# Three fills in a kernel's preparation: where the blank expert rows are sent, who clears the query frame, and which key rows are set

## The chip, the cores and the metric

The program runs on one core of a Trainium2 chip. The metric is the device time of one execution in microseconds (us). Five engines work side by side: TensorE (PE in the rows, PEld for its weight loads), VectorE (DVE), ScalarE (ACT), GpSimd (POOL) and SyncE (SP), which here only issues DMAs. An engine name with a q behind it (SPq, ACTq) is that engine's issue of DMAs.

## The reference, cut to what matters

Two layers, each an attention and a feed-forward part added to the residual stream. The change touches only the preparation of layer 0: layer norm, the products for query, key and value, the router of the experts.

```
xn = layernorm(x)                              # x: 8 batches x 512 tokens x 128
q, k, v = xn @ Wq.T + bq, xn @ Wk.T + bk, xn @ Wv.T + bv      # 16 heads of 8
attn = softmax(q k.T / sqrt(128)) v
xf = rmsnorm(xn) * ln_w
logits = xf @ Wg + bg                          # 8 experts, the top 2 are taken
ffn = sum over the 2 chosen experts of weight * (silu(xf W1a + b1a) * (xf W1b + b1b)) W2 + b2
x = x + attn @ Wo.T + bo + ffn                 # then layer 1
```

## The kernel before, in words

The program is a row of stages with a barrier between them: the preparation `prep`, the attention of layer 0, the experts, and layer 1. A stage ends when every engine has come to its end. Each engine has its own instruction list in program order, and semaphores tie the lists together.

In `prep` the 8 batches go through a pipeline of steps, one batch of 512 tokens a step (`step(c, p, ...)`; c is the batch, p = c % 2 one of two buffers). For each batch VectorE centres and scales the tokens (`norm`, L354 to L368), TensorE transposes them and makes the products q, k, v and the router's logits, and ScalarE moves them out of PSUM. Queries and keys are then cut into three bf16 parts each, whose sum is the fp32 value: ScalarE casts (L287, L290), GpSimd subtracts for the queries (L330, L333) and VectorE for the keys. SyncE writes the parts to the DRAM scratch `qscr` and `kscr` (L246).

Before that come statistics: VectorE takes the moments (L343), first of batch 0, then of batches 1 to 7, and GpSimd makes the two scales of each token (`scales`: L307 to L312) in three calls: batch 0, batches 1 and 2, batches 3 to 7. The third call stands in GpSimd's list at the head of step 1, so behind step 0's subtractions.

Four more things are prepared. `xs` in DRAM, from which the experts later read their rows, is filled with blank rows by one DMA from DRAM to DRAM (L251), 96 rows of 16192 fp32. `QZ` is the query frame in SBUF, [128, 2, 8, 2, 512] bf16: zeros, into which the attention's loads write some rows; its half 0 is loaded for batch 0 already in `prep` (`load_qk`, 12 DMAs for queries, L174, and 6 for keys, L179). `KS` is the key frame: of its 128 rows 96 are loaded, and 3 rows behind them (`MROWS`) must hold ones. `VA`, the frame of the values, is cleared and given ones by ScalarE at its end (L294, L296).

The weights and constants are 14 loads issued by ScalarE, the last of them `every` and `slot0`. PE's first transpose, ScalarE's first step and VectorE's step wait for all 14 (`s_w`).

One reuse matters. A batch's parts lie in one of two buffers, so ScalarE may fill the buffer of batch c only when the writes of batch c - 2 to DRAM have landed (`s_scr`):

```
if late:
    act.wait_ge(s_scr[p], turn() * WRITES)
```

For batch 4 that means all writes of batches 0 and 2. SyncE issues batch 0's and 1's writes, then `load_qk` of batch 0, and then the writes of batch 2 and on.

Of the kernel before, what the change touches and what calls it, by code (L numbers as in the profile page):

```python
# [9 lines left out]
B, T, F, H, D = 8, 512, 128, 16, 8  # L10
# [12 lines left out]
KROWS = SLOTS * D  # L23
# [46 lines left out]
def build(nc, a, out):  # L70
# [33 lines left out]
    with ctx:  # L104
# [77 lines left out]
        def prep(v_all, xf_tok, lg, QZ, KS, VA, s_qk):  # L182
# [4 lines left out]
            with stage() as (st, sem):  # L187
# [28 lines left out]
                         (slot0, a["slot0"].to_broadcast([P, NS]))]  # L216

                s_w, s_x, s_hn, s_one = sem("weights_loaded"), [sem("first_x_loaded"), sem("x_loaded")], sem("half_neg_set"), sem("ones_set")
                s_frame, s_vframe = sem("frames_set"), sem("value_frame_zero")
                s_st, s_sm, s_var, s_ps = sem("stats_ready"), sem("small_step"), sem("var_ready"), sem("pool_step")  # L220
                s_rstd, s_rms = sem("rstd_ready"), sem("rms_ready")
                s_xc, s_xn, s_xf, s_tn, s_tf = sem("centred"), sem("xn_ready"), sem("xf_ready"), sem("xn_transposed"), sem("xf_transposed")
# [11 lines left out]
                with nc.Block() as block:  # L234
                    @block.sync
                    def _(sp):
                        for c in range(B):
                            sp.dma_start(x_tok[:, c * TT:(c + 1) * TT, :],
                                         a["x"][c].rearrange("(i p) f -> p i f", p=P)).then_inc(s_x[min(c, 1)], 16)

                        def step(c, p, turn, edge):
                            for n, (scr, s_3) in enumerate(((qscr, s_q3), (kscr, s_k3))):
                                sp.wait_ge(s_3, c + 1)
                                dst = scr[bass.ds(c, 1)].rearrange("b h (s d) x t -> h (b d x) s t", d=D)
                                for hp in range(2):
                                    sp.dma_start(dst[hp], part[hp * 64:hp * 64 + 64, p, n, :, :]).then_inc(s_scr[p], 16)  # L246
                            if edge == 1:
                                sp.wait_ge(s_scr[0], WRITES)
                                sp.wait_ge(s_frame, 3)
                                load_qk(sp, QZ, KS, s_qk, 0, 0, (0, 1))  # L250
                        sp.dma_start(xs, a["blank"]).then_inc(s_cleared, 16)  # L251
                        pipelined(sp, B, 2, 2, 0, step)
                        for p in range(2):
                            sp.wait_ge(s_scr[p], WRITES * B // 2)
                        sp.wait_ge(s_cleared, 16)

                    @block.scalar
                    def _(act):
                        for dst, src in loads:
                            act.dma_start(dst[:, :], src).then_inc(s_w, 16)  # L260
                        act.wait_ge(s_one, 1)

                        def zero(dst, done):
                            nc.scalar.mul(dst, unit_col[:, :].to_broadcast([P, dst.shape[1]]), 0.0).then_inc(done, 1)
                        zero(QZ[:, 1].rearrange("p a s t -> p (a s t)"), s_frame)
                        act.wait_ge(s_w, 16 * len(loads))

                        def step(c, p, turn, edge):
                            late = edge is None or edge >= 2
                            act.wait_ge(s_tn, c + 1)  # L270
                            if late:
                                act.wait_ge(s_v, c - 1)
                            nc.scalar.copy(xnT[:, p, :], ps[:, 0, :]).then_inc(s_xnT, 1)
                            act.wait_ge(s_tf, c + 1)
                            if late:
                                act.wait_ge(s_lg, c - 1)
                            nc.scalar.mul(xfT[:, p, :], ps[:, 1, :], lnw[:, 0:1]).then_inc(s_xfT, 1)
                            if late:
                                act.wait_ge(s_scr[p], turn() * WRITES)
                            for n, (s_in, s_32, s_1, s_3) in enumerate(((s_q, s_q32, s_q1, s_q3), (s_k, s_k32, s_k1, s_k3))):  # L280
                                act.wait_ge(s_in, c + 1)
                                if late:
                                    act.wait_ge(s_3, c - 1)
                                nc.scalar.activation(qk32[:, p, n, :], ps[:, 2 + n, :], ACT.Identity,
                                                     bias=bqk[:, n:n + 1]).then_inc(s_32, 1)
                                act.wait_ge(s_32, c + 1)
                                nc.scalar.copy(part[:, p, n, 0, :], qk32[:, p, n, :]).then_inc(s_1, 1)  # L287
                            for n, (s_r, s_2) in enumerate(((s_qr, s_q2), (s_kr, s_k2))):
                                act.wait_ge(s_r, c + 1)
                                nc.scalar.copy(part[:, p, n, 1, :], qkr[:, n, :]).then_inc(s_2, 1)  # L290
                        pipelined(act, B, 2, 2, 2, step)
                        act.wait_ge(s_gap, 1)
                        nc.scalar.activation(ew[:, 6, :], ew[:, 5, :], ACT.Exp).then_inc(s_gexp, 1)
                        zero(VA[:, :, :, :].rearrange("p a b c -> p (a b c)"), s_vframe)  # L294
                        act.wait_ge(s_vframe, 1)
                        nc.scalar.mul(VA[:, :, :, 17:18].rearrange("p a b c -> p a (b c)"),  # L296
                                      unit_col[:, :].unsqueeze(2).to_broadcast([P, 2, TT * H]), 1.0).then_inc(s_frame, 1)

                    @block.gpsimd
                    def _(pool):  # L300
                        nc.gpsimd.memset(unit_col[:, :], 1.0).then_inc(s_one, 1)
                        nc.gpsimd.memset(half_neg, -0.5).then_inc(s_hn, 1)
                        link = Chain(pool, s_ps)

                        def scales(n, at):
                            pool.wait_ge(s_var, min(n, 2))
                            nc.gpsimd.tensor_tensor(rstd[:, at], var_eps[:, at], half_neg[:, at], ALU.pow).then_inc(s_rstd, 1)  # L307
                            pool.wait_ge(s_rstd, n)
                            link(nc.gpsimd.tensor_tensor(ms_a[:, at], rstd[:, at], rstd[:, at], ALU.mult))
                            link(nc.gpsimd.tensor_tensor(ms_b[:, at], ms_a[:, at], var[:, at], ALU.mult))  # L310
                            link(nc.gpsimd.tensor_scalar(ms_a[:, at], ms_b[:, at], RMS_EPS, None, ALU.add))
                            nc.gpsimd.tensor_tensor(rms[:, at], ms_a[:, at], half_neg[:, at], ALU.pow).then_inc(s_rms, 1)  # L312
                        pool.wait_ge(s_hn, 1)
                        scales(1, slice(0, TT))
                        nc.gpsimd.memset(KS[:, :, :, :], 1.0).then_inc(s_frame, 1)
                        nc.gpsimd.memset(QZ[:, 0, :, :, :], 0.0).then_inc(s_frame, 1)
                        scales(2, slice(TT, 3 * TT))

                        def step(c, p, turn, edge):
                            if edge == 1:  # L320
                                scales(3, slice(3 * TT, NT))
                            pool.wait_ge(s_rms, 3 if edge is None or edge >= 3 else (edge + 3) // 2)
                            pool.wait_ge(s_xn, c + 1)
                            nc.gpsimd.tensor_tensor(xf_tok[:, span(c, TT), 0:F], xnS[:, p, :, :],
                                                    rms[:, span(c, TT)].unsqueeze(2).to_broadcast([P, TT, F]),
                                                    ALU.mult).then_inc(s_rows, 1)
                            pool.wait_ge(s_q1, c + 1)
                            if edge is None or edge >= 1:
                                pool.wait_ge(s_q3, c)
                            nc.gpsimd.tensor_tensor(qkr[:, 0, :], qk32[:, p, 0, :], part[:, p, 0, 0, :],  # L330
                                                    ALU.subtract).then_inc(s_qr, 1)
                            pool.wait_ge(s_q2, c + 1)
                            nc.gpsimd.tensor_tensor(part[:, p, 0, 2, :], qkr[:, 0, :], part[:, p, 0, 1, :],  # L333
                                                    ALU.subtract).then_inc(s_q3, 1)
                        pipelined(pool, B, 2, 2, 2, step)
                        pool.wait_ge(s_rows, B)

                    @block.vector
# [1419 lines left out]
```

## Time and profile before

| | |
|---|---|
| median of three runs | 1183.87 us (1183.62 to 1184.92) |
| the profiled execution | 1183.37 us, of which the span of the trace is 1181.6 us |
| preparation in the trace | 0 to about 117 us |
| TensorE, VectorE, ScalarE, GpSimd busy | 81%, 73%, 60%, 56% of the span |
| mean granted clock of TensorE | 0.93 of full |

Busy shares are means over stages with different limits. For a change in the preparation only its first 120 us count: which engine waits for what there, and what is last at the barrier to the attention. Times in the rows count from the start of the span.

### The profile page before, as it was taken

To read this page: it belongs to the slowest core of one execution; us is meant where nothing else is said; L and a number is where in the kernel's file an instruction comes from. 1 tells how busy PE (TensorE), PEld (TensorE's weight loads), DVE (VectorE), ACT (ScalarE), POOL (GpSimd) and SP (SyncE) were. 2 spreads that over 40 slices of the span, in tenths; PEclk is the share of its full clock that TensorE was granted. 3 is DMA by queue.
4 is the path that set the end of the run, shared out by engine and by line. 5 is a ranking of instruction groups with operands and counts; after the bars stand their busy time and mean duration, and the time that the engine had idled before them with its cause. 6 is when DMAs were issued, how large, how long until landed. Compare 5 with 4: busy or idle time off the path is not lost. (4 is left out here: it accounts for less than half of the span.)

```text
span 1181.6 us, 17326 instructions
## 1 busy us (share of the span) xinstructions
PE 962.7 (81%) x4773; PEld 540.6 (46%) x4773; DVE 860.0 (73%) x1402; ACT 707.1 (60%) x1277; POOL 660.8 (56%) x616
## 2 busy tenths in 40 slices
PE   0663899899988999889778899989518999999995
PEld 0442122223232322223256677767305676667774
DVE  5467777777777777777267777777328999999993
ACT  2454166666666666666666767767315776676652
POOL 7642133333334331111247777777556999999995
PEclk9876599999999999999979999999759999999996
DMA  9253030302122120300054444343151110110000
GB/s 298 61 127 80 24 69 20 71 22 63 33 50 41 44 55 14 53 2 2 2 152 123 131 135 130 108 129 95 36 69 18 24 27 6 27 19 9 5 10 14
DMA packets 78177, 70.84 MB, mean 60 GB/s; under 512 B 14329, under 2 KB 68860, under 8 KB 77244
## 3 DMA queue, kind: packets, MB, share of 16 engines
q1 hardware_dynamic: 62652, 54.97, 18.1%
q0 software_dynamic: 13440, 14.56, 5.6%
q10 hardware_dynamic: 2016, 0.50, 0.2%
q8 instruction: 30, 0.49, 0.2%
q14 instruction: 39, 0.32, 0.1%
HBM read 50.86 MB, written 24.96 MB: 64 GB/s over the span
## 5 line engine op out<-in xcount | busy, mean ns | idle before, releaser
L739 DVE TENSOR_REDUCE mx_a<-ps 128x1 f32<-128x512 f32 x512 | 323.6, 682 | 111.2 <-PE ps L816 111.1
L681 ACT ACTIVATE PR_a<-ps 128x512 f32<-128x512 f32 x512 | 269.8, 602 | 94.6 <-PE ps L836 86.8
L836 PE MATMUL ps<-QZ,KS 99*128 99x512 bf16 x512 | 195.8, 388 | 39.2 <-ACT PR_a L681 38.6
L816 PE MATMUL ps<-KS,QZ 96*128 96x512 bf16 x512 | 204.4, 402 | 17.0 <-DMA bo_a<-in_bo 12.5
L156 POOL TENSOR_TENSOR mrow_a<-nm_a,unit_col 16x128 bf16<-16x128 f32 x32 | 12.4, 388 | 286.7 <-ACT nm_a L687 286.7
L1326 POOL TENSOR_TENSOR pv<-ex,qkv 128x2048 f32<-128x2048 f32 x32 | 150.7, 4710 | 11.6 <-ACT ex L1565 11.6
L848 PE MATMUL ps<-PR_a,VA 128*32 128x512 f32 x1024 | 139.2, 616 | 0.7 <-ACT PR_a L681 0.7
L816 PEld LDWEIGHTS ps<-KS,QZ 96*128 96x128 bf16 x512 | 50.5, 99 | 180.0 <-DVE mx_a L739 105.7
L979 POOL TENSOR_TENSOR w_lo_e<-raw_e,w_hi_e 128x512 fp32r<-128x512 f32 x69 | 89.2, 1307 | 65.1 <-ACT w_hi_e L1007 64.8
L1647 PE MATMUL ps<-prod,ident 128*128 128x256 f32 x512 | 114.2, 381 | 8.2 <-issue 7.6
L985 POOL DMA_INDIRECT ytok<-yt_e,dest_e x92 | 94.3, 1025 | 31.4 <-issue 24.0
L1647 PEld LDWEIGHTS ps<-prod,ident 128*128 128x128 f32 x512 | 96.0, 190 | 24.2 <-issue 11.6
L836 PEld LDWEIGHTS ps<-QZ,KS 99*128 99x128 bf16 x512 | 50.1, 99 | 102.9 <-ACT PR_a L681 64.5
L1123 PE MATMUL ps<-x_hi_e,w_hi_e 128*128 128x512 f32 x184 | 80.0, 435 | 19.3 <-DVE h_e L1073 19.3
L1445 DVE TENSOR_REDUCE o<-pv 128x128 f32<-128x2048 f32 x32 | 72.3, 2258 | 12.7 <-POOL pv L1326 12.7
L1073 DVE SCALAR_TENSOR_TENSOR h_e<-ps,bias_e,act_a_e 128x512 f32<-128x512 f32 x92 | 68.5, 745 | 15.4 <-ACT act_a_e L1025 13.6
L1046 ACT CAST h_hi_e<-h_e 128x512 fp32r<-128x512 f32 x92 | 57.0, 620 | 36.6 <-DVE h_e L1073 36.6
L1110 DVE TENSOR_TENSOR h_lo_e<-h_e,h_hi_e 128x512 fp32r<-128x512 f32 x92 | 73.7, 802 | 0.1
L1125 PE MATMUL ps<-x_hi_e,w_lo_e 128*128 128x512 f32 x184 | 73.4, 399 | 0.0
L1124 PE MATMUL ps<-x_lo_e,w_hi_e 128*128 128x512 f32 x184 | 73.1, 397 | 0.0
L651 POOL DMA_INDIRECT xs<-xf_tok,place x64 | 62.7, 979 | 16.4 <-issue 16.4
L161 DVE TENSOR_TENSOR prod<-ps,qkv 128x1792 f32<-128x1792 f32 x32 | 63.1, 2012 | 5.3 <-ACT qkv L1544 5.3
(236 smaller groups left out, 1783.8 us busy)
## 6 DMA issues: line engine op xcount, KB each, us to landing
QZ<-qscr SPq DMA_DIRECT2D x96, 64.0 KB
xs<-in_blank SPq DMA_DIRECT2D x1, 6072.0 KB, 23.0
xt_e<-xs SPq DMA_DIRECT2D x23, 264.0 KB, 3.9
raw_e<-in_W1a SPq DMA_DIRECT2D x23, 256.0 KB, 2.8
raw_e<-in_W1b SPq DMA_DIRECT2D x23, 256.0 KB, 3.3
raw_e<-in_W SPq DMA_DIRECT2D x23, 256.0 KB, 3.6
x_tok<-ytok POOLq DMA_DIRECT2D x16, 256.0 KB, 4.8
qscr<-part_p SPq DMA_DIRECT2D x16, 192.0 KB, 2.8
```

The source lines that it names most:

```text
L681: nc.scalar.activation(PR[:, u % 2, j, :], ps[:, pos % 3, :], ACT.Exp, scale=scale).then_inc(s_pr, 1)
L739: nc.vector.reduce_max(mx[:, g % 2, col:col + 1], ps[:, max_bank(g, u, i), :], AX.X).then_inc(s_mxr, 1)
L816: nc.tensor.matmul(ps[:, max_bank(g, u, i), :], q[:, qt * P:(qt + 1) * P], kk, start=True, stop=True).then_inc(s_mxp, 1)
L836: nc.tensor.matmul(ps[:, pos % 3, :], k[:, kt * P:(kt + 1) * P], q, start=True, stop=True).then_inc(s_sc, 1)
L848: last = nc.tensor.matmul(ps[32 * j:32 * j + 32, AVB, :], VA[:, p, kt * H + 4 * j + g, at:at + 32], PR[:, u % 2, j, :], start=(g % 2 == 0 ...
L979: nc.gpsimd.tensor_tensor(w_lo[s % NB][:, n, :], raw[s % 2][:, n, :], w_hi[s % NB][:, n, :].bitcast(FP32), ALU.subtract).then_inc(s_wlo, 1)
L985: nc.gpsimd.indirect_dma_start(out=ytok[:, :], out_offset=bass.IndirectOffsetOnAxis(ap=dest[:, s % 4, i:i + 1], axis=0), in_=yt[:, s % 2, ...
L1110: nc.vector.tensor_tensor(h_lo[:, ft, :], h32[:, ft % 2, :], h_hi[:, ft, :].bitcast(FP32), ALU.subtract).then_inc(s_lo, 1)
L1123: nc.tensor.matmul(out, hi, m_hi, start=start, stop=False)
L1125: return nc.tensor.matmul(out, lo, m_hi, start=False, stop=stop)
L1326: nc.gpsimd.tensor_tensor(pv[:, k, :].rearrange("p (h d g) -> p h d g", d=D, g=H), ex[:, j % 2, k, :].rearrange("p (h g) -> p h g", g=H).u ...
L1647: last = nc.tensor.matmul(ps[:, SC, k * HH:(k + 1) * HH], ident[:, :], prod[:, j % 2, k, d * HH:(d + 1) * HH], start=d == 0, stop=d == D - 1)
```

## The change

Three edits in `prep`, and nothing outside it. The DMA of the blank rows goes from SyncE's list behind the loads of `x` to the place behind `load_qk` of batch 0, inside step 1. Half 0 of the query frame is now cleared by ScalarE at its start, where half 1 was cleared before, with a semaphore of its own (`s_zero`), and half 1 at ScalarE's very end. GpSimd's two memsets behind its first call of `scales` are gone; a memset of the three key rows alone stands at GpSimd's end, behind its last batch.

```diff
-                s_frame, s_vframe = sem("frames_set"), sem("value_frame_zero")
+                s_zero, s_frame, s_vframe = sem("query_frame_zero"), sem("frames_set"), sem("value_frame_zero")
...
                                 sp.wait_ge(s_scr[0], WRITES)
-                                sp.wait_ge(s_frame, 3)
+                                sp.wait_ge(s_zero, 1)
                                 load_qk(sp, QZ, KS, s_qk, 0, 0, (0, 1))
-                        sp.dma_start(xs, a["blank"]).then_inc(s_cleared, 16)
+                                sp.dma_start(xs, a["blank"]).then_inc(s_cleared, 16)
                         pipelined(sp, B, 2, 2, 0, step)
...
-                        zero(QZ[:, 1].rearrange("p a s t -> p (a s t)"), s_frame)
+                        zero(QZ[:, 0].rearrange("p a s t -> p (a s t)"), s_zero)
                         act.wait_ge(s_w, 16 * len(loads))
...
                                       unit_col[:, :].unsqueeze(2).to_broadcast([P, 2, TT * H]), 1.0).then_inc(s_frame, 1)
+                        zero(QZ[:, 1].rearrange("p a s t -> p (a s t)"), s_frame)
...
                         scales(1, slice(0, TT))
-                        nc.gpsimd.memset(KS[:, :, :, :], 1.0).then_inc(s_frame, 1)
-                        nc.gpsimd.memset(QZ[:, 0, :, :, :], 0.0).then_inc(s_frame, 1)
                         scales(2, slice(TT, 3 * TT))
...
                         pipelined(pool, B, 2, 2, 2, step)
+                        pool.wait_ge(s_q3, B)
+                        nc.gpsimd.memset(KS[2 * KROWS:2 * KROWS + MROWS, :, :, :], 1.0).then_inc(s_frame, 1)
                         pool.wait_ge(s_rows, B)
```

SyncE's list at the start of the program, before and after in one (rows with a minus stand only before, with a plus only after; the numbers behind a name are the tile's shape, x12 is twelve of them in a row):

```order
@@ -1,5 +1,4 @@
 L235 UNCONDITIONAL_BRANCH
 L238 DMA x_tok<-in_x 128x4x128 x8
-L251 DMA xs<-in_blank 96x16192
 L246 DMA qscr<-part_p 64x3x512 x2
 L246 DMA kscr<-part_p 64x3x512 x2
@@ -13,4 +12,5 @@
 L179 DMA KS<-kscr 16x4096
 L179 DMA KS<-kscr 8x4096
+L251 DMA xs<-in_blank 96x16192
 L45 UNCONDITIONAL_BRANCH
 L45 ISA
```

The blank rows left the place ahead of the first writes of parts and now stand between the last key load of batch 0 and the loop that writes the parts of batch 2.

GpSimd's list from the last instruction of its first `scales` on, before (L307 to L312 are one call of `scales`):

```order
L312 TENSOR_TENSOR small_p<-small_p 128x4
L315 MEMSET KS 128x8192
L316 MEMSET QZ 128x8192
L307 TENSOR_TENSOR small_p<-small_p 128x8
L309 TENSOR_TENSOR small_p<-small_p 128x8
```

And the end of its list in this stage, after the change (every line has moved by one or more):

```order
L323 TENSOR_TENSOR xf_tok<-xnS_p,small_p 128x4x128
L329 TENSOR_TENSOR qkr_p<-qk_p,part_p 128x512
L332 TENSOR_TENSOR part_p<-qkr_p,part_p 128x512
L336 MEMSET KS 3x8192
L234 UNCONDITIONAL_BRANCH
```

The two large memsets between the first and the second `scales` are gone, and one over 3 partitions with the same 8192 elements a partition follows the last subtraction.

ScalarE's last instructions of the stage, after the change:

```order
L290 CAST part_p<-qkr_p 128x512 x2
L293 ACTIVATE ew_p<-ew_p 128x32
L264 ACTIVATE VA<-unit_col 128x5248
L296 ACTIVATE VA<-unit_col 128x128
L264 ACTIVATE QZ<-unit_col 128x8192
L234 UNCONDITIONAL_BRANCH
```

The clearing of `QZ` at the end is new there; the one at ScalarE's start stays, with the other half as its target.

## Rows read from the trace of the kernel before

**Rows 1.** Waits of 0 to 120 us: engine, line, what for; us in total, times, longest.
```profile
PE ps L481 <- DMA slot_p<-in_slot: 31.2, 1, 31.2
...
POOL qkr_p L330 <- ACT part_p L287: 23.8, 7, 10.2
...
ACT qk_p L284 <- DMA kscr<-part_p: 8.0, 1, 8.0
```

**Rows 2.** Timeline of 17 to 40 us, DVE and POOL: start, length, instruction [idle before].
```profile
17.76 6.92 POOL L316 MEMSET QZ<- 128x8192 bf16 x1
...
21.47 0.21 DVE L74 TENSOR_TENSOR small_p<-stats_p 128x28 f32<-128x28 f32 x1
21.71 3.00 DVE L75 TENSOR_SCALAR small_p<-small_p 128x28 f32<-128x28 f32 x1
...
25.68 0.18 DVE L80 TENSOR_SCALAR small_p<-small_p 128x28 f32<-128x28 f32 x1
...
28.77 1.67 POOL L312 TENSOR_TENSOR small_p<-small_p 128x8 f32<-128x8 f32 x1
30.41 1.04 POOL L324 TENSOR_TENSOR xf_tok<-xnS_p,small_p 128x512 f32<-128x512 f32 x1
...
36.55 1.16 POOL L330 TENSOR_TENSOR qkr_p<-qk_p,part_p 128x512 f32<-128x512 f32 x1 [5.10 <-ACT part_p L287]
...
39.56 3.98 POOL L307 TENSOR_TENSOR small_p<-small_p 128x20 f32<-128x20 f32 x1
```

**Rows 3.** Timeline of SyncE's issues, 0 to 73 us: start, length of issuing, DMAs.
```profile
0.75 7.21 SPq L238 DMA_DIRECT2D x_tok<-in_x  x8
8.00 0.63 SPq L251 DMA_DIRECT2D xs<-in_blank  x1
...
55.30 8.75 SPq L174 DMA_DIRECT2D QZ<-qscr  x12
64.09 2.68 SPq L179 DMA_DIRECT2D KS<-kscr  x6
67.16 1.56 SPq L246 DMA_DIRECT2D qscr<-part_p  x2
68.83 1.30 SPq L246 DMA_DIRECT2D kscr<-part_p  x2
```

**Rows 4.** DMA issues of 0 to 130 us: KB each, median us from issue to landing.
```profile
xs<-in_blank SPq DMA_DIRECT2D x1, 6072.0 KB, 23.0
...
wq_p<-in_WqT ACTq DMA_DIRECT2D x1, 64.0 KB, 3.3
...
every_p<-in_every ACTq DMA_DIRECT2D x1, 64.0 KB, 17.3
```

**Rows 5.** Timeline: VectorE after the last load of `x`, ScalarE at batch 4.
```profile
13.13 1.04 DVE L343 BATCH_NORM_STATS2 stats_p<-x_tok  x4 [1.39 <-DMA x_tok<-in_x]
...
75.77 0.69 ACT L284 ACTIVATE qk_p<-ps,bqk_p 128x512 f32<-128x512 f32 x1 [7.99 <-DMA kscr<-part_p]
```

**Rows 6.** Busy time by stretch: length; PE, PEld, DVE, ACT, POOL; PEclk, DMA share, GB/s.
```profile
68.00:76.00 8.00, 6.80 (x28) 4.75 (x26) 2.35 (x4) 0.23 (x1) 0.00 (x0) 0.67 0.90 235
...
76.00:101.00 25.00, 16.17 (x76) 10.79 (x76) 15.01 (x22) 17.92 (x30) 14.64 (x11) 0.79 0.39 103
```

**Rows 7.** Timeline: ScalarE's clearing at the start, and the end of the preparation.
```profile
10.45 7.03 ACT L264 ACTIVATE QZ<-unit_col 128x8192 bf16<-128x8192 f32 x1
...
98.79 1.51 POOL L333 TENSOR_TENSOR part_p<-qkr_p,part_p 128x512 bf16<-128x512 f32 x1 [1.02 <-ACT part_p L290]
...
106.02 0.23 ACT L293 ACTIVATE ew_p<-ew_p 128x32 f32<-128x32 f32 x1 [6.08 <-DVE ew_p L430]
...
106.28 0.18 DVE L433 TENSOR_SCALAR ew_p<-ew_p 128x32 f32<-128x32 f32 x1
...
110.74 0.43 ACT L296 ACTIVATE VA<-unit_col 128x128 f32<-128x128 f32 x1
...
116.36 0.18 DVE L468 TENSOR_SCALAR slot_key<-of_slot_p 128x23 f32<-128x23 f32 x1
```

## The prediction, made before the changed kernel was run

> **What bounds the kernel now.** The change lies in the preparation, so I read its first 120 us: the list of waits, the timeline of GpSimd and VectorE where the memsets stand, SyncE's list of issues with the times to landing, and the timeline of the end.
>
> The waits [rows 1] show three that matter. TensorE does nothing until 31.2 us, when the last small load, `slot_p`, lands. GpSimd waits 23.8 us in all for ScalarE's casts in front of L330. And ScalarE waits 8.0 us, once, for writes to `kscr`.
>
> The first wait comes from the blank rows. SyncE issues them at 8.00 [rows 3] and they land 23.0 later, at 31.0 [rows 4]. `slot_p` lands with them. A load of 64 KB from ScalarE's queue took 3.3 us ahead of them (`wq_p`) and 17.3 among them (`every_p`) [rows 4]. So while this DMA of 6072 KB moves, what is issued behind it waits, even from another queue.
>
> The timeline [rows 2] shows the second part of the front. VectorE's L75 takes 3.00 us where L80, an operation of the same kind and size, takes 0.18. It starts inside GpSimd's memset of `QZ` (17.76 to 24.68) and ends 0.03 behind it. The second `scales` waits for this chain and ends at 30.44. L324 follows, and then GpSimd stands 5.10 us until the cast of batch 0, which is late because TensorE began at 31.2. The third `scales` (L307, 39.56) sits behind that, and the batches from 1 on wait for it.
>
> The third wait is the buffer of batch 4: at 75.77 ScalarE goes on, after 7.99 us for the DMA of `kscr` [rows 5]. SyncE issued batch 2's writes only at 67.16 to 70.13, behind 18 loads of batch 0 that take it from 55.30 to 66.77 [rows 3]. From 68 to 76 us ScalarE is busy 0.23 us, GpSimd not at all, while the DMA engines are at 0.90 [rows 6]: this stretch is bound by the queue.
>
> **The change part by part.** The sum is made against the profiled execution, 1183.37 us, which is 0.50 below the median of the three runs.
>
> *Memsets out of GpSimd's front.* L75 falls from 3.00 to L80's 0.18: 2.82 us earlier. `scales` itself loses nothing, since its start waits for VectorE. The Trainium skill, "SBUF — State Buffer", section "Who interferes with whom", says that `tensor_scalar` in a two-port mode and GpSimd lock each other out for a whole instruction; L75's end at the memset's end agrees.
>
> *Blank rows out of the front.* All weights then land well before 17.48, where ScalarE ends its clearing of `QZ` [rows 7] (same length as before, other half). From TensorE's first transpose (31.2) to the cast that lets L330 start (36.55) it was 5.4 us, so that cast is there by about 22.9. L330 can start once L324 is done, at 31.45 - 2.82 = 28.6. GpSimd's wait of 5.10 is gone as well, and both add up: 2.82 + 5.10 = 7.9 us earlier. The third `scales` starts at 31.6 in place of 39.56, and batches 1 to 3 follow 7.9 earlier. Bounds: 2.82, if the cast were still late; 9.3, if the last of `x` lands earlier and VectorE's idle 1.39 [rows 5] goes too. I take 7.9, since seven batches of `x` are already ahead of the blank rows in the queue, and 22.9 leaves nearly 6 us of slack.
>
> *Blank rows in their new place.* SyncE ends the key loads at 66.77 - 7.9 = 58.9 and issues the blank rows there, 0.63 us. The next entries in the same queue are batch 2's writes. Those let ScalarE into batch 4. What the blank rows take in the queue is read from the front: the last of `x` landed at 13.13 [rows 5], the blank rows, next in the queue, at 31.0: 17.9 us. Nothing covers it: in the row of 68 to 76 us all engines but TensorE already have next to nothing to do, and what TensorE does there is ahead of ScalarE's wait. So ScalarE goes on at 75.77 - 7.9 + 17.9 = 85.8, **10.0 us later** than before. Behind it stand both query and key casts of batch 4, then GpSimd, VectorE, SyncE and all batches to 7. The clock adds nothing: it is 0.67 of full in the stretch of the old wait and 0.79 behind it [rows 6], so TensorE comes back from an idle stretch in either kernel. Bounds of the 17.9: 14.0, which `every_p` lost (17.3 - 3.3), and 23.0, the whole time from issue to landing. I take the one read in the same queue.
>
> Here a page speaks. The Trainium skill, "DMA: Bandwidth & Descriptors", section "Queues, rings and completion order", says that an engine consumes a queue's descriptors in ring order, and that their completion need not be in order. The first half agrees with `x` landing 17.9 before the blank rows; the second is taken up as a rival.
>
> *Clearing of half 1 at ScalarE's end.* ScalarE's L296 ends at 111.17 [rows 7]. Another 7.03 us bring it to 118.2. VectorE's last instruction, which closed the stage, ends at 116.54. So ScalarE is now last at the barrier, by **1.7 us**. ScalarE is idle for 6.08 us ahead of L293, but the clearing is not put there. Bounds: 0, if something else holds the barrier, and 1.7 plus what delays L293.
>
> *Key rows at GpSimd's end.* The memset has 8192 elements a partition, over 3 partitions. No row has such a one; below, next to nothing, above, the 6.92 us of 128 partitions. I take 6.92. It starts behind the last L333, at 100.3, and ends at 107.2. VectorE's router chain runs beside it; its L433, a `tensor_scalar` at 106.28, may be held to 107.2, 0.9 us. VectorE then ends by 117.5, still ahead of ScalarE: no cost. If the chain's other operations were held too, the cost is a rival. L74, a `tensor_tensor` inside the `QZ` memset, took 0.21 [rows 2], so I do not expect that.
>
> *The wait for `s_zero`* in place of three frames costs nothing: it is set at 17.5, SyncE comes to it near 47.
>
> Sum: -7.9 + 17.9 + 1.7 = +11.7, so 1183.37 + 11.7 = **1195.1 us**. The attention, the experts and layer 1 start later and are otherwise untouched.
>
> **The rivals.**
>
> *The small writes pass the blank rows.* If batch 2's writes complete without waiting, the batch-4 stall keeps its length, and the gain at the front stays: -7.9 + 1.7 = -6.2, 1177.2 us. It decides as soon as the blank rows cost the writes less than 6.2 us. The page's rule on completion out of order would allow it. By the rows it would need two DMAs of one queue to go side by side at full size; `every_p`, 64 KB and from another queue, lost 14.0 us. Chance 0.10.
>
> *A partial delay.* If the writes lose between 4 and 8.5 us, front gain and new wait cancel: within 2.4 us of before. The same rows speak against it, and no row shows so small a loss. Chance 0.04.
>
> *GpSimd's last memset holds up the router chain.* If VectorE's reductions and its operations with two inputs were held until 107.2, the chain from 100.8 on and L293 with it come 6.4 us later, and with it ScalarE's clearing: 1195.1 + 6.4 = 1201.5. Against it L74's 0.21; no row shows a reduction beside a memset. Chance 0.06.
>
> **How the numbers follow.** The forecast has 0.80, the rivals 0.10, 0.04 and 0.06. The bounds of the queue's price give 1191.2 (14.0) to 1200.2 (23.0), those of the front 1193.7 (9.3) to 1200.2 (2.82), and no cost at the barrier 1193.4. Two low ends together come to 1189. The range 1189 to 1201 takes these in and leaves the rivals out at both ends, nearly 0.2. What counts as no change is 0.2%, some 2.4 us, about what a measurement of this kernel can tell. Faster 0.10, within it 0.04, slower 0.86.
>
> **What the profile after would show.** Right: L75 near 0.2; TensorE's first transposes at 13 to 18 us; the third `scales` near 31.6; the blank rows issued near 59 with some 21 to 23 us to landing; ScalarE's wait at batch 4 for the DMA some 18 us longer and ending near 86; ScalarE's clearing as the last thing before the attention. Wrong: that wait ending near 68 (the writes pass), L330 still waiting for casts of batch 0 (no gain in front), or L419 and what follows stretched to the end of the memset. The forecast fails most of all if the queue is not what lets batch 4 go on.

## The result, and the profile after

The changed kernel takes 1194.66 us in the median of four runs (1192.39 to 1197.14), the kernel before 1183.74 (1182.70 to 1184.92). The ratio is 1.0092, with a 95% interval from 1.0069 to 1.0116: slower by about 11 us. The profiled execution is the longest of the four, 1197.14 us with a span of 1195.3.

First the waits of the first 120 us, as in [rows 1]: engine, line, what for; us in total, times, longest.

```profile
POOL qkr_p L329 <- ACT part_p L287: 38.5, 6, 28.3
...
ACT qk_p L284 <- DMA kscr<-part_p: 26.1, 1, 26.1
...
PE ps L482 <- DMA slot_p<-in_slot: 13.3, 1, 13.3
```

TensorE now starts at 13.3 us in place of 31.2. But ScalarE's one wait for the DMA of `kscr` went from 8.0 to 26.1 us, and GpSimd's longest wait for a cast is now the one behind it.

The front, GpSimd and VectorE, beside [rows 2] (start, length, instruction, idle before it):

```profile
21.88 0.18 DVE L75 TENSOR_SCALAR small_p<-small_p 128x28 f32<-128x28 f32 x1
...
26.12 1.67 POOL L313 TENSOR_TENSOR small_p<-small_p 128x8 f32<-128x8 f32 x1
27.75 1.04 POOL L323 TENSOR_TENSOR xf_tok<-xnS_p,small_p 128x512 f32<-128x512 f32 x1
...
28.75 1.60 POOL L329 TENSOR_TENSOR qkr_p<-qk_p,part_p 128x512 f32<-128x512 f32 x1
...
31.08 1.56 POOL L332 TENSOR_TENSOR part_p<-qkr_p,part_p 128x512 bf16<-128x512 f32 x1 [0.73 <-ACT part_p L290]
...
32.60 3.98 POOL L308 TENSOR_TENSOR small_p<-small_p 128x20 f32<-128x20 f32 x1
```

L75 is back at 0.18, L329 has no idle time in front of it, and the third `scales` starts at 32.60 in place of 39.56: the front gained 6.96 us.

SyncE's issues and ScalarE at batch 4, beside [rows 3, 5]:

```profile
57.25 2.90 SPq L179 DMA_DIRECT2D KS<-kscr  x6
...
60.19 0.58 SPq L251 DMA_DIRECT2D xs<-in_blank  x1
...
61.16 1.55 SPq L246 DMA_DIRECT2D qscr<-part_p  x2
...
62.81 1.30 SPq L246 DMA_DIRECT2D kscr<-part_p  x2
...
64.38 14.61 SPq L246 DMA_DIRECT2D qscr<-part_p  x2
...
86.98 0.69 ACT L284 ACTIVATE qk_p<-ps,bqk_p 128x512 f32<-128x512 f32 x1 [26.10 <-DMA kscr<-part_p]
```

Batch 2's four writes are issued by 64.1, right behind the blank rows, and ScalarE goes on at 86.98. SyncE itself is held while it issues the next two, 14.61 us, but these belong to batch 3, and ScalarE's wait is not for them. The stretch between, by windows (length; PE, PEld, DVE, ACT, POOL; PEclk, DMA share, GB/s), shows that nothing covers it:

```profile
68.00:87.00 19.00, 0.00 (x0) 0.00 (x0) 0.00 (x0) 0.02 (x1) 0.00 (x0) 0.55 0.86 305
```

DMA issues, KB each and us to landing, beside [rows 4]:

```profile
xs<-in_blank SPq DMA_DIRECT2D x1, 6072.0 KB, 24.7
...
every_p<-in_every ACTq DMA_DIRECT2D x1, 64.0 KB, 5.4
```

`every_p` came down from 17.3 to 5.4, and the blank rows took 24.7 in their new place (21 to 23 were forecast): issued at 60.19, they landed at 84.9, and ScalarE went on 2.1 us later.

The end of the preparation, beside [rows 7]:

```profile
112.92 6.92 POOL L336 MEMSET KS<- 3x8192 bf16 x1
...
113.33 0.41 DVE L420 TENSOR_REDUCE ew_p<-lg 128x32 f32<-128x256 f32 x1
...
118.35 0.19 DVE L431 TENSOR_TENSOR ew_p<-ew_p 128x32 f32<-128x32 f32 x1
...
118.83 1.04 DVE L434 TENSOR_SCALAR ew_p<-ew_p 128x32 f32<-128x32 f32 x1
...
123.53 7.02 ACT L264 ACTIVATE QZ<-unit_col 128x8192 bf16<-128x8192 f32 x1
...
129.27 0.18 DVE L469 TENSOR_SCALAR slot_key<-of_slot_p 128x23 f32<-128x23 f32 x1
...
131.41 0.38 SPq L591 DMA_DIRECT2D wo_a<-in_WoT  x1
```

ScalarE's clearing ends at 130.55, VectorE at 129.45. The first DMA of the attention is issued at 131.41; before it was 117.62. That is 13.8 us later, and the spans differ by 13.7, so between these two executions nothing was won or lost behind the barrier.

### The profile page after: what moved, and what is told of

It reads as the page before. It is cut to its first block and busy times, and to the rows that moved or that the text cites. A ratio compares the mean times of both kernels' runs of the same rounds, so it can differ in the third digit from the quotient of the medians.

```text
span 1195.3 us, 17327 instructions
## 1 busy us (share of the span) xinstructions
PE 969.6 (81%) x4773; PEld 546.0 (46%) x4773; DVE 858.8 (72%) x1402; ACT 714.0 (60%) x1278; POOL 654.2 (55%) x615
## 3 DMA queue, kind: packets, MB, share of 16 engines
q1 hardware_dynamic: 62652, 54.97, 18.2%
## 5 line engine op out<-in xcount | busy, mean ns | idle before, releaser
L817 PE MATMUL ps<-KS,QZ 96*128 96x512 bf16 x512 | 204.8, 402 | 18.2 <-DMA bo_a<-in_bo 13.8
L1327 POOL TENSOR_TENSOR pv<-ex,qkv 128x2048 f32<-128x2048 f32 x32 | 150.7, 4710 | 11.8 <-ACT ex L1566 11.7
L980 POOL TENSOR_TENSOR w_lo_e<-raw_e,w_hi_e 128x512 fp32r<-128x512 f32 x69 | 89.1, 1306 | 64.4 <-ACT w_hi_e L1008 64.1
L1648 PEld LDWEIGHTS ps<-prod,ident 128*128 128x128 f32 x512 | 96.2, 190 | 24.1 <-issue 11.6
L1074 DVE SCALAR_TENSOR_TENSOR h_e<-ps,bias_e,act_a_e 128x512 f32<-128x512 f32 x92 | 68.6, 746 | 15.8 <-ACT act_a_e L1026 13.7
## 6 DMA issues: line engine op xcount, KB each, us to landing
xs<-in_blank SPq DMA_DIRECT2D x1, 6072.0 KB, 24.7
```

The costliest lines, as they stand in the source:

```text
L817: nc.tensor.matmul(ps[:, max_bank(g, u, i), :], q[:, qt * P:(qt + 1) * P], kk, start=True, stop=True).then_inc(s_mxp, 1)
L980: nc.gpsimd.tensor_tensor(w_lo[s % NB][:, n, :], raw[s % 2][:, n, :], w_hi[s % NB][:, n, :].bitcast(FP32), ALU.subtract).then_inc(s_wlo, 1)
L1327: nc.gpsimd.tensor_tensor(pv[:, k, :].rearrange("p (h d g) -> p h d g", d=D, g=H), ex[:, j % 2, k, :].rearrange("p (h g) -> p h g", g=H).u ...
L1648: last = nc.tensor.matmul(ps[:, SC, k * HH:(k + 1) * HH], ident[:, :], prod[:, j % 2, k, d * HH:(d + 1) * HH], start=d == 0, stop=d == D - 1)
```

## The experiments

My theory: the loss is the blank rows' 18 us in the DMA engines ahead of batch 2's writes; the front does gain 7, and the clearing at the end costs a little over 1. The rivals: the clearing, the key memset or TensorE's longer idle stretch is the loss; or the blank rows cost by their order in SyncE's queue and not by the engines they take. Three times of each trace tell them apart: the start of the third `scales` (what the front gained), the end of ScalarE's wait at batch 4, and the first DMA of the attention.

| kernel | median us | ratio to before, 95% | third `scales` | batch 4 goes on | attention's first DMA |
|---|---|---|---|---|---|
| before | 1183.74 | | 39.56 | 75.77 | 117.62 |
| the change | 1194.66 | 1.0092 (1.0069 to 1.0116) | 32.60 | 86.98 | 131.41 |
| 1 blank rows first | 1183.36 | 0.9992 (0.9973 to 1.0012) | 39.85 | 75.61 | 117.84 |
| 2 blank rows behind the weights | 1173.26 | 0.9932 (0.9905 to 0.9959) | 32.54 | 68.72 | 110.89 |
| 3 both halves cleared at the start | 1191.46 | 1.0072 (1.0044 to 1.0100) | 32.30 | 84.99 | 128.34 |
| 4 blank rows from GpSimd's queue | 1190.60 | 1.0080 (1.0047 to 1.0113) | 32.10 | 85.89 | 128.02 |
| 5 half of the rows moved | 1182.89 | 0.9992 (0.9967 to 1.0016) | 32.44 | 74.72 | 117.91 |
| 6 all three fills placed anew | 1175.95 | 0.9939 (0.9916 to 0.9961) | 32.65 | 68.55 | 109.51 |
| 7 before, blank rows behind the weights | 1179.58 | 0.9962 (0.9938 to 0.9987) | 35.30 | 71.33 | 113.19 |
| 8 blank rows twice | 1210.68 | 1.0223 (1.0175 to 1.0271) | 32.28 | 104.39 | 146.39 |

Each ratio is to runs of the kernel before that were made together with that kernel's runs; their medians lie between 1183.29 and 1183.83 us, and a ratio need not be the quotient of two medians. The three times are read from one execution of each kernel. What follows the barrier takes between 1057.4 us (experiment 2, 1168.3 - 110.89) and 1064.8 (experiment 3, 1193.1 - 128.34) in these traces, although no kernel differs there. So terms of 1 to 3 us are read at the barrier, not from the medians.

**1. Blank rows first.** The changed kernel, with one edit undone:

```diff
+                        sp.dma_start(xs, a["blank"]).then_inc(s_cleared, 16)
                         pipelined(sp, B, 2, 2, 0, step)
...
-                                sp.dma_start(xs, a["blank"]).then_inc(s_cleared, 16)
```

> The changed kernel with the blank rows alone put back behind the loads of x; everything else of the change stays. Theory (the blank rows' place in the queue is what costs; the front's gain needs both the missing memset and the early weights): L75 stays at 0.18, but TensorE waits until about 31 again, the third scales starts near 39.5 as in the kernel before, and ScalarE gets into batch 4 near 75.8. Left over is the clearing at ScalarE's end, +1.2 to +1.7: 1185.0 us, not clearly apart from the kernel before. Rival (the clearing, the late key memset or the longer idle of TensorE are what cost): it stays above 1189.

Its timeline, TensorE's first transpose, GpSimd's wait for the cast of batch 0 and its third `scales`:

```profile
31.12 1.12 PE L482 MATMUL ps<-ident,xnS_p 128*128 128x128 f32 x4 [31.12 <-DMA slot_p<-in_slot]
...
36.49 1.16 POOL L329 TENSOR_TENSOR qkr_p<-qk_p,part_p 128x512 f32<-128x512 f32 x1 [8.37 <-ACT part_p L287]
...
39.85 3.98 POOL L308 TENSOR_TENSOR small_p<-small_p 128x20 f32<-128x20 f32 x1
```

With this one edit undone the loss is gone. The memset's absence alone gains nothing in front: GpSimd then waits 8.37 us, not 5.10, for the same late cast. At the barrier it is 0.2 us behind the kernel before, not the 1.2 or more expected for the clearing: its batches 4 to 7 took 23.68 us in place of 24.53, a difference that goes with TensorE's clock (see the part on the prediction).

**2. Blank rows behind the weights.** In place of that, SyncE waits for the 14 loads first:

```diff
+                        sp.wait_ge(s_w, 16 * len(loads))
+                        sp.dma_start(xs, a["blank"]).then_inc(s_cleared, 16)
```

> The changed kernel with the blank rows issued behind the loads of x, but only once all weights have landed (near 13.4 us). Theory: the front's gain of 7.0 stays, no blank rows stand ahead of batch 2's writes, ScalarE gets into batch 4 near 68.8 after a wait of 8, and the clearing at the end costs 1.2: 1183.7 - 7.0 + 1.2 = 1178 us (1176.5 to 1179.5). Rival (the loss has another source than the queue): 1189 or more. A second rival (the blank rows, now beside batch 0's writes, hold those up): batch 2 starts late and the gain shrinks to 1181 to 1184.

```profile
68.72 0.69 ACT L285 ACTIVATE qk_p<-ps,bqk_p 128x512 f32<-128x512 f32 x1 [8.39 <-DMA kscr<-part_p]
```

That row is ScalarE at batch 4: the wait is 8.39, close to the 7.99 before, and its end lies 18.26 ahead of the changed kernel's: the price of the blank rows between these two executions. The median is below the range that I gave; at the barrier the gain is 6.7 where I had 5.8 (batches 4 to 7 took 0.9 less than before), and the rest lies behind the barrier, which the edit does not touch.

**3. Both halves cleared at the start.**

```diff
                         zero(QZ[:, 0].rearrange("p a s t -> p (a s t)"), s_zero)
+                        zero(QZ[:, 1].rearrange("p a s t -> p (a s t)"), s_frame)
...
-                        zero(QZ[:, 1].rearrange("p a s t -> p (a s t)"), s_frame)
```

> The changed kernel with both halves of the query frame cleared by ScalarE at its start. Theory: VectorE is last at the barrier again, some 1.1 us earlier than ScalarE's clearing was; batch 0's cast comes near 28, still ahead of the subtraction at 28.75, so the front loses nothing: 1.1 us below the changed kernel in the trace, 1193.5 us by its median. Rival (the clearing ahead of batch 0 makes batch 0's casts late): the third scales starts later than 32.6 and nothing is won. With the changed kernel's runs 5 us apart, the trace's times at the barrier decide, not the median.

The stretch that the clearing sets runs from the router's last difference (L431, from which ScalarE's last work starts) to the attention's first DMA. Its two ends, before:

```profile
105.79 0.19 DVE L430 TENSOR_TENSOR ew_p<-ew_p 128x32 f32<-128x32 f32 x1
...
117.62 0.38 SPq L590 DMA_DIRECT2D wo_a<-in_WoT  x1
```

and in this experiment:

```profile
116.16 0.19 DVE L431 TENSOR_TENSOR ew_p<-ew_p 128x32 f32<-128x32 f32 x1
...
128.34 0.38 SPq L591 DMA_DIRECT2D wo_a<-in_WoT  x1
```

It is 13.06 us in the changed kernel (118.35 to 131.41), 11.83 before and here 12.18. So the clearing at the end cost 0.9 us, and 0.35 remain, the held L434. The front lost nothing: the third `scales` at 32.30.

The attention starts 3.1 us earlier than in the changed kernel, not 0.9, because batch 4 goes on 2.0 earlier, at 84.99, with a front only 0.3 earlier. The edit does not touch the blank rows, so one filling in one place cost 16.3 us here (84.99 - 68.72, against experiment 2) and 18.3 in the changed kernel: single executions differ by that much.

**4. Blank rows from GpSimd's queue.** GpSimd issues them behind batch 3, SyncE no longer:

```diff
+                            if edge == 3:
+                                nc.gpsimd.dma_start(xs, a["blank"]).then_inc(s_cleared, 16)
-                        pipelined(pool, B, 2, 2, 2, step)
+                        pipelined(pool, B, 2, 4, 2, step)
```

> The changed kernel with the blank rows issued by GpSimd behind its last subtraction of batch 3, near 58.6 us, so at about the same time but from another queue. Theory A (the 16 engines are what is taken; the other queue's writes go between the blank rows and are held nearly as long): ScalarE gets into batch 4 between 80 and 88, 1188 to 1196 us. Theory B (what costs is standing behind the blank rows in one queue): it gets in near 69 to 72, 1178 to 1181 us. In between, the two share: the wait's end says by how much.

Its timeline, SyncE's writes of batch 2, GpSimd's issue between them, and ScalarE at batch 4:

```profile
59.41 1.55 SPq L246 DMA_DIRECT2D qscr<-part_p  x2
60.40 0.79 POOL L334 DMA_DIRECT2D xs<-in_blank  x1
61.07 1.30 SPq L246 DMA_DIRECT2D kscr<-part_p  x2
62.64 1.39 SPq L246 DMA_DIRECT2D qscr<-part_p  x2
...
85.89 0.69 ACT L283 ACTIVATE qk_p<-ps,bqk_p 128x512 f32<-128x512 f32 x1 [24.72 <-DMA kscr<-part_p]
```

Another queue, and still 17.2 us later than without (85.89 - 68.72). Theory B falls: standing behind the blank rows in one queue is not what costs. What the two queues share is taken, and the time is the one that theory A gave for the engines; whether it is these or the memory behind them that sets the pace, no run separates. SyncE's own issuing was not held this time: its next two writes, at 62.64, took 1.39. The Trainium skill, "DMA: Bandwidth & Descriptors", section "Issuing engines are not separate DMA queues", says that DMAs started by ScalarE, SyncE or GpSimd all run on the same 16 DMA engines and interleave. The run is in line with the first, and of interleaving it shows little: the write issued 1.0 us ahead of the blank rows landed after 4.6 us, while those of batch 2 issued beside or behind them took 19.4 to 24.1, nearly all of the 24.5 that the blank rows took.

**5. Half of the rows.** One half behind the weights, the other in the changed place:

```diff
-                                sp.dma_start(xs, a["blank"]).then_inc(s_cleared, 16)
+                                sp.dma_start(xs[NS * CH // 2:NS * CH], a["blank"][NS * CH // 2:NS * CH]).then_inc(s_cleared, 16)
+                        sp.wait_ge(s_w, 16 * len(loads))
+                        sp.dma_start(xs[0:NS * CH // 2], a["blank"][0:NS * CH // 2]).then_inc(s_cleared, 16)
```

> The changed kernel with half of the blank rows behind the weights and the other half in the changed place. Theory (what stands ahead in the queue is served first, so the price goes with its bytes): ScalarE gets into batch 4 some 9 us earlier than in the changed kernel, near 78; batches 4 to 7 take nearly as long as before the change; 1194.7 - 9 - 0.5 = 1185 us (1183 to 1187.5). Rival (the price is fixed, by the order of two DMAs or by one wait and not by bytes): the wait ends near 87 or near 69.

ScalarE at batch 4:

```profile
74.72 0.69 ACT L286 ACTIVATE qk_p<-ps,bqk_p 128x512 f32<-128x512 f32 x1 [14.31 <-DMA kscr<-part_p]
```

The median is 0.1 us below the range that I gave, but the wait's end is not where I had it, near 78: half of the rows cost 6.0 us (74.72 - 68.72), not 9. So the price grows with the bytes, but not in proportion.

**8. The rows twice.** The second time into a scratch of the same size:

```diff
                                 sp.dma_start(xs, a["blank"]).then_inc(s_cleared, 16)
+                                sp.dma_start(xs2, a["blank"]).then_inc(s_cleared, 16)
```

> The changed kernel with the blank rows sent twice, one behind the other, the second time into a scratch that nothing reads. Theory (what stands ahead in the queue is served first, 3 us for each row of an engine): ScalarE gets into batch 4 another 17.9 us later, near 105 (103 to 107), 1212 us. Half of the rows had cost 6.0 rather than 9: if the price were below its share throughout, the second time would cost 12 and the wait end near 99. If the writes passed, it would end near 87 as with one.

```profile
64.75 34.61 SPq L247 DMA_DIRECT2D qscr<-part_p  x2
...
104.39 0.69 ACT L286 ACTIVATE qk_p<-ps,bqk_p 128x512 f32<-128x512 f32 x1 [44.33 <-DMA kscr<-part_p]
```

ScalarE goes on 17.4 us after the changed kernel's 86.98. Half, one and two fillings cost 6.0, 16.3 to 18.3 (experiments 3 and 4 and the changed kernel) and 35.7 us. From half to two it is 29.7, so 19.8 for a filling, and the first half costs 3.9 less than its share of that. With half, one and two ScalarE goes on 2.0 to 2.1 us behind the landing of the last blank rows (at 72.8, 84.9 and 102.4, the start of the issue and the time to landing added). Why the first half costs less is not settled.

**7. Only the blank rows, in the kernel before.**

```diff
+                        sp.wait_ge(s_w, 16 * len(loads))
                         sp.dma_start(xs, a["blank"]).then_inc(s_cleared, 16)
```

> The kernel before with one thing changed: the blank rows are issued once all weights have landed (near 13 us), in the same place of the queue; both memsets stay in GpSimd's front. Theory (the two parts of the front's gain are separate, and the memset's 2.8 counts only once the weights are early): L75 stays near 3.0, the second scales ends near 30.4, and L330 follows without its wait of 5.1; beside VectorE's work GpSimd's two subtractions cost 0.85 more, so the third scales starts near 35.4 (39.56 before, 32.5 with both), and the time falls by 4.2: 1179.5 us (1178 to 1181). Rival (nearly all of the gain is the memset's or nearly all is the weights'): the third scales near 39 or near 32.5.

```profile
22.08 2.68 DVE L75 TENSOR_SCALAR small_p<-small_p 128x28 f32<-128x28 f32 x1
...
35.30 3.98 POOL L308 TENSOR_TENSOR small_p<-small_p 128x20 f32<-128x20 f32 x1
```

VectorE's L75 is still held, 2.68 us, and the third `scales` starts 4.26 earlier. With experiment 1: early weights alone gain 4.26, the memset's absence alone nothing, both 6.9 to 7.5.

**6. All three fills placed anew.** Experiments 2 and 3 together, and the key frame set where GpSimd stands idle:

```diff
                         scales(1, slice(0, TT))
+                        nc.gpsimd.memset(KS[:, :, :, :], 1.0).then_inc(s_frame, 1)
...
-                        pool.wait_ge(s_q3, B)
-                        nc.gpsimd.memset(KS[2 * KROWS:2 * KROWS + MROWS, :, :, :], 1.0).then_inc(s_frame, 1)
```

> Each of the three fills where the trace has room for it: blank rows once the weights have landed, both halves of the query frame cleared by ScalarE at its start, and the key frame (whole, as before) set by GpSimd between its first and second scales, where it stands idle 12.4 us. Theory: the front's gain of 7.0 stays, L75 at 0.18 since the memset ends near 18, nothing at the barrier but VectorE, no operation of the router chain held (1.04 down to 0.18): 1183.7 - 7.0 = 1176.7 us (1175.5 to 1178.5). Rival: the clearing of both halves makes batch 0 late, and the gain falls below 5 us.

Its end:

```profile
97.67 0.19 DVE L431 TENSOR_TENSOR ew_p<-ew_p 128x32 f32<-128x32 f32 x1
...
98.15 0.18 DVE L434 TENSOR_SCALAR ew_p<-ew_p 128x32 f32<-128x32 f32 x1
...
109.51 0.38 SPq L591 DMA_DIRECT2D wo_a<-in_WoT  x1
```

L434 is at 0.18, the stretch from L431 to the attention's first DMA is 11.84, as before, and the attention starts 8.1 us earlier than before the change and 1.4 earlier than in experiment 2. It beats the kernel before (0.9939); by the medians it cannot be told from experiment 2, whose interval covers the same.

## Why the prediction was right

Forecast were 1195.1 us, measured are 1194.66, and the mechanism was the one forecast: a gain in front, lost again and more behind the blank rows. That the two times lie 0.4 us apart is luck. The sum was made from one execution to another, and there it was 2.1 us short: 11.7 against the 13.8 that the profiled execution shows at the barrier. That execution is the longest of the four, and the medians differ by 10.9. Step by step, from the traces:

- **Front, -7.9: measured -6.96.** Both parts were there, and the wait of 5.10 was gone in full. What I left out: L329 and L332 now run beside VectorE's work on batch 1, two-input operations like themselves, and take 1.60 and 1.56, where in the kernel before they took 1.16 [rows 2] and 1.15. That is 0.85 of the missing 0.96.
- **Blank rows in the queue, +17.9: measured +18.2** (86.98 - 75.77 + 6.96), and 18.26 against experiment 2. The time between the landing of `x` and of the blank rows was the right row to price it by. That it came out within 0.3 us is luck too: against experiment 2, experiments 3 and 4 read 16.3 and 17.2 for the same filling, and scaled by bytes the price misses for half of the rows (6.0, not 9). The range of 14.0 to 23.0 was wide, and all of these for a whole filling lie in it.
- **Clock, 0: measured +1.35.** From the end of the wait to GpSimd's last subtraction of batch 7 it takes 24.53 us before (75.77 to 100.30) and 25.88 after (86.98 to 112.86). I had argued that TensorE comes back from an idle stretch in either kernel. That holds, but the clock rose and fell again behind it. In the changed kernel it was granted in full (1.00, 2.4 GHz) from 97.98 to 99.98, TensorE was idle for 1.24 us up to 100.11, and from 100.98 to 103.98 it was 0.50 (1.2 GHz). The stretch from 12 to 16 us behind the end of the wait holds both (columns as above, PEclk is third from the end); below it the product of the keys of batch 6:

```profile
98.98:102.98 4.00, 2.87 (x4) 1.30 (x5) 2.79 (x5) 2.84 (x5) 0.84 (x1) 0.71 0.73 178
...
101.49 1.92 PE L488 MATMUL ps<-xnT_p,wk_p 128*128 128x512 f32 x2
```

and in experiment 4, the same stretch and product behind a wait of 24.72 us:

```profile
97.89:101.89 4.00, 4.00 (x26) 3.04 (x27) 3.93 (x6) 2.92 (x5) 2.64 (x2) 1.00 0.70 181
...
98.72 1.02 PE L489 MATMUL ps<-xnT_p,wk_p 128*128 128x512 f32 x2
```

There batches 4 to 7 took 23.57 us. Over the ten traces it is 23.46 to 23.68 in five, and 24.53 to 25.88 in five, the kernel before and the changed one among these. In the five longer ones the clock falls below 1.00 again behind its rise, in the others it does not. So the 1.35 goes with the clock, and the long wait alone is not its cause: experiments 4 and 8 have waits of 24.72 and 44.33 us and are among the short ones. Which of the two a kernel gets was not settled.
- **End of the preparation, +1.7: measured +1.23.** L434 was held by the memset as worked out (1.04 in place of 0.18, to 119.87). I had put that at no cost, behind ScalarE's clearing; experiment 3 splits the 1.23 into 0.88 for the clearing and 0.35 for the held L434.

These four give -6.96 + 18.17 + 1.35 + 1.23 = 13.79.

The rivals fell on the rows named for them. The writes did not pass the blank rows, from the same queue or (experiment 4) from another, and the loss was no partial one. GpSimd's memset did not hold the router chain: reductions and operations with two inputs beside it kept their length, L420 for example 0.41; only the `tensor_scalar` was held. The Trainium skill, "SBUF — State Buffer", section "Who interferes with whom", says that a reduction never contends with GpSimd, and that a two-input operation contends only with one that reads; the trace agrees with both.

## What to carry to other kernels

A large fill costs what it holds up among the DMAs, wherever it stands in a list: look for the first small transfer behind it that an engine waits for, and price it by the time between landings in the same trace. That gave the price of a whole filling to within 2 us, but not that of half of one. The place for it is a stretch in which nothing that is waited for is issued, here the 19 us between the landing of the weights and the first writes; here another queue did not help. Two delays in a row on two engines (a held instruction and a late load) may give their full gain only when both go: taking away the memset alone showed nothing, the late weights alone 4.26 us, both some 7.

## What the runs showed of the hardware that was not expected

A memset over 3 partitions took as long as one over 128 with the same elements a partition: 6.92 us for both (L336 after, L316 before [rows 2]). The prediction had taken this as its upper bound, without a row for it.

SyncE was itself held while what it had issued before was still on its way: two writes that otherwise take some 1.4 us to issue took 14.61 behind one filling of blank rows and 34.61 behind two, while with the blank rows in GpSimd's queue SyncE's issuing kept its length, 1.39.
